# The taps of a depthwise 31x31 convolution as high and low halves in one line, loaded by one transfer a channel

## The chip, the cores and the metric

The kernel runs on the eight cores of one Trainium2 chip. Every core runs the same program on its own arrangement of the data, with no exchange between them. The metric is the device time of one execution, in microseconds, set by the slowest core.

## What is computed

Two blocks act on x of shape (16, 96, 56, 56). The change touches the first half of the first block, a layer norm over the channels followed by two depthwise convolutions, each with a batch norm whose statistics run over the whole batch:

```python
def _dw_conv_bn(x, w, gamma, beta):
    C = x.shape[1]; k = w.shape[-1]; p = k // 2
    y = conv_general_dilated(x, w, (1, 1), ((p, p), (p, p)), feature_group_count=C)
    mean, var = jnp.mean(y, axis=(0, 2, 3)), jnp.var(y, axis=(0, 2, 3))
    return (y - mean) * rsqrt(var + 1e-5) * gamma + beta
...
x = x + _dw_conv_bn(_ln_c(x), w_large, ...) + _dw_conv_bn(_ln_c(x), w_small, ...)   # 31x31 and 5x5, 96 channels
t = _to_tokens(x); t = t + ffn(_ln_t(t))           # binary weights, activations scaled by group
x = x + window_attention(_ln_c(x)); t = t + experts(_ln_t(t))   # 7x7 windows, 12 heads; 4 experts, top 2
```

## The kernel before

Because the batch norm needs the whole batch, each core convolves all 16 images for all 96 channels (`convolve`), keeps two images of its own, and then does the feed-forward block, the attention and the experts for those. `norm_statistics` runs first: it reads all of x in 24 chunks (`p_x_in`, 896 KB each) for mean and deviation of the layer norm, and in passing it writes the taps into lines.

The taps are float32 and are used as two float16 numbers, a high half and the low half that is left over; the products are high by high, high by low and low by high (L487, L488, L489). The 31x31 kernel becomes, for a channel, 5 x 3 matrices of 128x128, each a piece of a banded matrix that maps a tile of 8 rows and 16 columns of the image to another. To make them, VectorE lays the taps of a channel out in a line in which column j of the kernel begins at j times STEP (40 elements: 8 + 31 + 1), with zeros around. The lines of all channels go out to device memory, high halves in `lines[0]`, low halves in `lines[1]` (ACT's queue, in the chunk LINES_STORED). From there `load_taps` (L116) reads, for a half of a channel, 128 overlapping rows: partition (column c, row r) gets RUN = 1920 elements = 3840 bytes from element c x STEP + r on. That is one transfer of 480 KB a half, two a channel, into one of RING = 3 buffers `taps`. ACT spreads the high half into `p_matrices` (`spread_high`, L543), DVE the low half (`spread_low`, L614): each copies 5 x 48 runs of 8 elements, 16 bytes a run, one run a STEP. After both have been read, ACT issues the load for the channel three on (`load_next_taps`). The first three channels' taps are issued by SP at the end of `norm_statistics`.

SP's queue has all other transfers of the convolution, in the order of `staggered`, per pair of channels: the next x (`x_c`, 448 KB), eight moves of the halves of x into tiles (`tile_x`, L414, which the large matmuls read), eight moves of result rows (`p_y_rows`, L401, after ACT has copied them out of PSUM), and the 5x5 taps of the pair two on (`small_taps`, L127, 416 KB in rows of 832 bytes, issued once the small convolution of the pair that used the buffer is done). Every fourth pair there is a piece of x for the sum at the end. So the 16 DMA engines serve two queues: q1 of SP and q10 of ACT.

Per channel TensorE does 45 large and 15 small matmuls in a fixed order; it waits for both spreads, for `tile_x`, and for `small_taps` ahead of the small ones. In the experts, at the end of the kernel, `m_gates` loads one row of 6272 bytes from device memory into all of 96 partitions.

## Time and profile before

| what | us |
|---|---|
| three runs shown | 1832.16, 1843.14, 1997.81 |
| their median | 1843.14 |
| the profiled execution | 1831.23 |
| its span on core 7, the slowest | 1829.5 |
| its span on core 3, the fastest | 1801.4 |

The profile is one execution, seen core by core; times in it count from the first instruction of the core. A DMA engine is busy while it works on a packet, which here is one row of a transfer, and a share of 1.00 means that all 16 are busy all the time (it can pass 1 a little where packets overlap). The releaser behind an idle time is the event that ended it.

### The profile page before, as it was taken

To read this page: it belongs to the slowest core of one execution; us is meant where nothing else is said; L and a number is where in the kernel's file an instruction comes from. 1 tells how busy PE (TensorE), PEld (TensorE's weight loads), DVE (VectorE), ACT (ScalarE), POOL (GpSimd) and SP (SyncE) were. 2 spreads that over 40 slices of the span, in tenths; PEclk is the share of its full clock that TensorE was granted. 3 is DMA by queue.
4 is the path that set the end of the run, shared out by engine and by line. 5 is a ranking of instruction groups with operands and counts; after the bars stand their busy time and mean duration, and the time that the engine had idled before them with its cause. 6 is when DMAs were issued, how large, how long until landed. Compare 5 with 4: busy or idle time off the path is not lost. (4 is left out here: it accounts for less than half of the span.)

```text
span 1829.5 us, 35485 instructions; the slowest of 8 cores (1801.4 to 1829.5 us)
## 1 busy us (share of the span) xinstructions
PE 1560.8 (85%) x13050; PEld 1062.9 (58%) x13050; DVE 1317.0 (72%) x2484; ACT 1019.0 (56%) x1483; POOL 711.1 (39%) x794
## 2 busy tenths in 40 slices
PE   7749998899999999999688676638888886789998
PEld 3327776676777777777455233316666664656665
DVE  5975765577666666666489666668888786758887
ACT  3434544454555555555355354428777775557776
POOL 6630221221222222222386688824444444313333
PEclk9879999999999999999899788869888888569999
DMA  8789999999999999999200000000000000012221
GB/s 285 212 221 215 219 215 224 190 230 225 238 234 226 234 239 229 231 215 222 62 1 1 0 1 0 0 1 2 2 2 2 3 2 2 2 29 67 67 67 40
DMA packets 150205, 212.95 MB, mean 116 GB/s; under 512 B 63892, under 2 KB 112728, under 8 KB 149906
## 3 DMA queue, kind: packets, MB, share of 16 engines
q1 hardware_dynamic: 120632, 116.16, 26.5%
q10 hardware_dynamic: 29402, 94.53, 22.8%
q8 instruction: 105, 1.72, 0.4%
q14 instruction: 66, 0.54, 0.1%
HBM read 180.32 MB, written 3.80 MB: 101 GB/s over the span
## 5 line engine op out<-in xcount | busy, mean ns | idle before, releaser
L487 PE MATMUL p_large<-tile_x,p_matrices 128*128 128x240 f16 (+5 forms) x1440 | 426.2, 296 | 22.0 <-DMA tile_x<-p_pix_x 22.0
L488 PE MATMUL p_large<-tile_x,p_matrices 128*128 128x240 f16 (+5 forms) x1440 | 425.9, 296 | 0.0
L489 PE MATMUL p_large<-tile_x,p_matrices 128*128 128x240 f16 (+5 forms) x1440 | 425.6, 296 | 0.0
L467 POOL TENSOR_TENSOR x<-x,p_small_part 128x336 f32<-128x336 f32 x48 | 43.8, 913 | 598.5 <-ACT p_small_part L584 552.6
L543 ACT ACTIVATE p_matrices<-taps 128x1920 f16<-128x1920 f16 x96 | 172.3, 1795 | 35.9 <-issue 35.8
L487 PEld LDWEIGHTS p_large<-tile_x,p_matrices 128*128 128x128 f16 x1440 | 145.4, 101 | 71.3 <-issue 23.9
L1699 POOL TENSOR_TENSOR a_p_lo<-a_p_f,a_p_hi 128x384 f16<-128x384 f32 x128 | 114.1, 912 | 166.8 <-ACT a_p_f L1566 166.0
L489 PEld LDWEIGHTS p_large<-tile_x,p_matrices 128*128 128x128 f16 x1440 | 141.3, 98 | 49.3 <-issue 1.6
L488 PEld LDWEIGHTS p_large<-tile_x,p_matrices 128*128 128x128 f16 x1440 | 141.3, 98 | 48.5 <-issue 1.0
L620 DVE BATCH_NORM_STATS2 p_part<-p_y 128x6 f32<-128x448 f32 x96 | 60.2, 627 | 145.5 <-PE p_means L528 87.6
L2150 DVE TENSOR_TENSOR m_h_lo<-m_h,m_h_hi 128x1176 f16<-128x1176 f32 x64 | 129.0, 2016 | 32.5 <-ACT m_h_hi L2140 32.5
L487 PE MATMUL p_small<-p_pix_x,small_taps 128*128 128x336 f16 (+2 forms) x480 | 126.9, 280 | 19.6 <-DMA small_taps<-small_lines 19.6
L488 PE MATMUL p_small<-p_pix_x,small_taps 128*128 128x336 f16 (+2 forms) x480 | 134.4, 280 | 0.0
L561 ACT ACTIVATE p_y<-p_large 128x336 f32<-128x336 f32 x96 | 42.4, 442 | 153.4 <-PE p_large L489 153.4
L2170 POOL TENSOR_TENSOR x<-x,m_y 96x392 f32<-96x392 f32 x64 | 65.7, 1026 | 153.1 <-DVE m_y L2158 153.1
L489 PE MATMUL p_small<-p_pix_x,small_taps 128*128 128x336 f16 (+2 forms) x480 | 119.5, 280 | 0.0
L614 DVE COPY p_matrices<-taps 128x1920 f16<-128x1920 f16 x96 | 109.5, 1141 | 0.0
L1073 POOL TENSOR_SCALAR f_h<-f_h 128x420 f32<-128x420 f32 x42 | 94.6, 2252 | 38.2 <-DVE f_h_hi L1037 38.2
L572 ACT ACTIVATE p_y_small<-p_small,p_in_image 128x448 f32<-128x448 f32 x96 | 60.9, 635 | 81.4 <-PE p_small L489 81.3
L1017 ACT ACTIVATE f_h<-f_y,f_scale 128x1344 f32<-128x1344 f32 x42 | 57.9, 1381 | 76.4 <-POOL f_h_lo L1075 57.4
L584 ACT ACTIVATE p_small_part<-p_y_small,p_offset,p_gain 128x168 f32<-128x168 f32 x96 | 61.0, 691 | 69.2 <-DVE p_offset L658 69.1
L2136 ACT ACTIVATE m_h<-m_y 128x1176 f32<-128x1176 f32 x64 | 73.7, 1151 | 39.9 <-PE m_y L2111 39.8
(346 smaller groups left out, 4300.7 us busy)
## 6 DMA issues: line engine op xcount, KB each, us to landing
taps<-lines ACTq DMA_DIRECT2D x186, 480.0 KB, 9.3
p_x_in<-in_x_pix SPq DMA_DIRECT2D x24, 896.0 KB, 8.4
x_c<-in_x_pix SPq DMA_DIRECT2D x48, 448.0 KB, 11.0
small_taps<-small_lines SPq DMA_DIRECT2D x48, 416.0 KB, 9.1
tile_x<-p_pix_x SPq DMA_DIRECT2D x288, 56.0 KB
m_gates<-gates SPq DMA_DIRECT2D x16, 588.0 KB, 4.2
x<-in_x_rev SPq DMA_DIRECT2D x12, 672.0 KB, 10.8
p_y_rows<-p_y SPq DMA_DIRECT2D x288, 21.0 KB
```

Source lines behind the costliest of these rows:

```text
L487: pe.matmul(out, t_hi, hi, start=first, stop=False)
L488: pe.matmul(out, t_hi, lo, start=False, stop=False)
L489: return pe.matmul(out, t_lo, hi, start=False, stop=last)
L543: act.activation(spread_to(c, 0), every_shift(c, 0), ACT.Copy).then_inc(hi_spread, 1)
L572: act.activation(y_small[:, n % SMALL_PAIRS, v, :], small[:, c % 2, 0:COLS], ACT.Identity, scale=in_image[:, 0:1]).then_inc(small_copied, 1)
L584: act.activation(by_slot(small_part[:, n % PARTS, v, :]), slots, ACT.Identity, scale=gain[:, n % PARTS, 2 * v + 1:2 * v + 2], bias=offset[ ...
L614: dve.tensor_copy(spread_to(c, 1), every_shift(c, 1)).then_inc(lo_spread, 1)
L1073: pool.tensor_scalar(own(h, t % 2), own(h, t % 2), QMAX, None, ALU.min).then_inc(pool_clipped, 1)
L1699: pool.tensor_tensor(p_lo[:, u, bank].rearrange("p h q -> p (h q)"), p_f[:, u, bank], p_hi[:, u, bank].rearrange("p h q -> p (h q)"), ALU. ...
L2136: act.activation(h[:, u], y1[:, u, :, 0:TILE], ACT.Gelu, scale=1.0 / W_SCALE).then_inc(active[u], 1)
L2150: dve.tensor_tensor(h_lo[:, s % 4], h[:, u], h_hi[:, s % 4], ALU.subtract).then_inc(lo_made[u], 1)
L2170: pool.tensor_tensor(tile_of(T * i + v), tile_of(T * i + v), y[:, u, :], ALU.add).then_inc(added[u], 1)
```

## The change

High and low halves of a channel lie in one line, interleaved by columns: column j of the high half begins at j x STEP, of the low half LOW_AT = 40 elements further, and STEP is 80 now. RUN becomes 3840 elements, 7680 bytes, LINE 5048 elements. One transfer of 128 rows of 7680 bytes (960 KB) brings both halves of a channel. The spreads read their runs of 8 elements 80 elements apart, the low ones from LOW_AT on. The buffers keep their size. In `norm_statistics` one line tile takes the place of two, with one memset and one store for two; the store stands behind the low halves. Semaphore counts follow.

```diff
--- before.py
+++ after.py
@@ -34,7 +34,8 @@
 TR, TC = 8, 16
 RBLOCKS, CBLOCKS = HW // TR, 4
 BROW = RBLOCKS * B
-STEP = TR + KL + 1
+LOW_AT = TR + KL + 1
+STEP = 2 * LOW_AT
 LARGE_AT = TC * STEP + TR
 RUN = 3 * TC * STEP
 LINE = RUN + (TC - 1) * STEP + TR
@@ -116,9 +117,8 @@
 def load_taps(eng, lines, channel_buffers, c):
 
     (x_c, taps, small_taps, x_loaded, t_loaded, small_loaded) = channel_buffers
-    for half in range(2):
-        eng.dma_start(taps[c % RING][:, half, :], bass.AP(lines.tensor, lines.offset + (half * C + c) * LINE,
-                                                          [[STEP, TC], [1, TR], [1, RUN]])).then_inc(t_loaded[c % RING], 16)
+    eng.dma_start(taps[c % RING][:], bass.AP(lines.tensor, lines.offset + c * LINE, [[STEP, TC], [1, TR], [1, RUN]])
+                  ).then_inc(t_loaded[c % RING], 16)
 
 
 def load_small_taps(sp, small_lines, channel_buffers, n):
@@ -148,7 +148,7 @@
 
     FFN_TOTALS, ATTENTION_BIASES = 5, 16
 
-    LINES_STORED = 8
+    LINES_STORED, STORES = 8, 3
 
     PAIRED = 17
     with nc.cleanup_on_exit(), ExitStack() as ctx:
@@ -156,8 +156,7 @@
         sem = nc.alloc_semaphore
         wl = sb("p1_wl", [C, KL, KL])
         ws = sb("p1_ws", [C, KS, KS])
-        line_hi = sb("p1_line_hi", [C, LINE], F16)
-        line_lo = sb("p1_line_lo", [C, LINE], F16)
+        line = sb("p1_line", [C, LINE], F16)
         small_hi = sb("p1_small_hi", [C, SMALL_LINE], F16)
         small_lo = sb("p1_small_lo", [C, SMALL_LINE], F16)
         x_in = sb("p1_x_in", [PIX, XRING, CH, COLS])
@@ -191,7 +190,7 @@
                 sp.dma_start(x_in[:, n % XRING], x_pix[n]).then_inc(x_loaded[n % XRING], 16)
             for n in range(PLACES):
                 load_pair(sp, x_pix, channel_buffers, n)
-            sp.wait_ge(lines_stored, 64)
+            sp.wait_ge(lines_stored, 16 * STORES)
             for c in range(RING):
                 load_taps(sp, lines, channel_buffers, c)
             for n in range(SMALL_RING):
@@ -208,16 +207,15 @@
                 act.activation(x_sq[:, n % SQRING], x_in[:, n % XRING], ACT.Square).then_inc(squared, 1)
                 if n == LINES_STORED:
                     act.wait_ge(hi_made, 2)
-                    act.dma_start(lines[0], line_hi[:]).then_inc(lines_stored, 16)
                     act.dma_start(small_lines[:, 0], small_hi[:]).then_inc(lines_stored, 16)
                     act.wait_ge(lo_made, 2)
-                    act.dma_start(lines[1], line_lo[:]).then_inc(lines_stored, 16)
+                    act.dma_start(lines, line[:]).then_inc(lines_stored, 16)
                     act.dma_start(small_lines[:, 1], small_lo[:]).then_inc(lines_stored, 16)
                 if n == ATTENTION_BIASES + 2:
                     attention.copy(act)
                 if n == ATTENTION_BIASES + 5:
                     attention.place(act)
-            act.wait_ge(cleared, 5)
+            act.wait_ge(cleared, 4)
             act.wait_ge(stat, 4)
             act.activation(var[:], var[:], ACT.Sqrt, bias=eps[:, 0:1]).then_inc(dev_done, 1)
             attention.end(act)
@@ -254,20 +252,20 @@
         @block.vector
         def _(dve):
             dve.memset(total_sq[:], 0.0).then_inc(sums_cleared, 1)
-            for t in (line_hi, line_lo, small_hi, small_lo):
+            for t in (line, small_hi, small_lo):
                 dve.memset(t[:], 0.0).then_inc(cleared, 1)
             dve.memset(eps[:], LNC_EPS).then_inc(cleared, 1)
             dve.wait_ge(sums_cleared, 1)
 
             def taps_lines():
-                dve.wait_ge(cleared, 5)
+                dve.wait_ge(cleared, 4)
                 dve.wait_ge(w_loaded, 32)
-                kernels = ((wl, line_hi, line_lo, LARGE_AT, STEP, KL), (ws, small_hi, small_lo, SMALL_AT, PITCH, KS))
-                for w, hi, lo, at, pitch, k in kernels:
+                kernels = ((wl, line, line, LARGE_AT, LOW_AT, STEP, KL), (ws, small_hi, small_lo, SMALL_AT, 0, PITCH, KS))
+                for w, hi, lo, at, low, pitch, k in kernels:
                     dve.tensor_scalar(taps_of(hi, at, pitch, k), w[:], W_SCALE, None, ALU.mult).then_inc(hi_made, 1)
                 dve.wait_ge(hi_made, 2)
-                for w, hi, lo, at, pitch, k in kernels:
-                    dve.scalar_tensor_tensor(taps_of(lo, at, pitch, k), w[:], W_SCALE, taps_of(hi, at, pitch, k),
+                for w, hi, lo, at, low, pitch, k in kernels:
+                    dve.scalar_tensor_tensor(taps_of(lo, at + low, pitch, k), w[:], W_SCALE, taps_of(hi, at, pitch, k),
                                              ALU.mult, ALU.subtract).then_inc(lo_made, 1)
 
             between = {0: taps_lines, 2: lambda: ffn.first(dve), 4: lambda: attention.first(dve), FFN_TOTALS + 3: lambda: ffn.second(dve)}
@@ -370,8 +368,8 @@
 
         def every_shift(c, half):
 
-            whole = taps[c % RING][:, half, :]
-            return bass.AP(whole.tensor, whole.offset, [list(whole.ap[0]), [TR, 5], [STEP, 3 * TC], [1, TR]])
+            whole = taps[c % RING][:]
+            return bass.AP(whole.tensor, whole.offset + LOW_AT * half, [list(whole.ap[0]), [TR, 5], [STEP, 3 * TC], [1, TR]])
 
         def spread_to(c, half):
 
@@ -538,7 +536,7 @@
 
             def spread_high(c):
 
-                act.wait_ge(t_loaded[c % RING], 32 * (c // RING + 1))
+                act.wait_ge(t_loaded[c % RING], 16 * (c // RING + 1))
                 before(act, large_made, c - 1)
                 act.activation(spread_to(c, 0), every_shift(c, 0), ACT.Copy).then_inc(hi_spread, 1)
 
@@ -609,7 +607,7 @@
 
             def spread_low(c):
 
-                dve.wait_ge(t_loaded[c % RING], 32 * (c // RING + 1))
+                dve.wait_ge(t_loaded[c % RING], 16 * (c // RING + 1))
                 before(dve, large_made, c - 1)
                 dve.tensor_copy(spread_to(c, 1), every_shift(c, 1)).then_inc(lo_spread, 1)
 
@@ -2192,7 +2190,7 @@
 def program(nc, x_pix, x_rev, in_group, w_large, w_small, bn_scale, bn_shift, w1t, b1, w2t, b2, qkv_w, qkv_b, proj_w, proj_b,
             bias_table, rel_index, gate_w, gate_b, ew1, eb1, ew2, eb2, out):
     dram = lambda name, shape, dt=F32: nc.dram_tensor(name, shape, dt).ap()
-    lines = dram("lines", (2, C, LINE), F16)
+    lines = dram("lines", (C, LINE), F16)
     small_lines = dram("small_lines", (C, 2, SMALL_LINE), F16)
     bias_dram = dram("biases", (2 * HEADS, WTOK * WTOK), F16)
     gate_dram = dram("gates", (TILES, EXPERTS, TILE))
@@ -2225,7 +2223,7 @@
         tile_x = right("tile_x", [PIX, RING, CBLOCKS, 2, 2, BROW], F16)
         tiles_set = nc.alloc_semaphore("tiles_set")
         channel_buffers = (right("x_c", [PIX, PLACES, 2, COLS], F32),
-                           [right(f"taps{u}", [PIX, 2, RUN], F16) for u in range(RING)],
+                           [right(f"taps{u}", [PIX, RUN], F16) for u in range(RING)],
                            [right(f"small_taps{u}", [PIX, 4, SMALL_RUN], F16) for u in range(SMALL_RING)],
                            [nc.alloc_semaphore(f"x_loaded{u}") for u in range(PLACES)],
                            [nc.alloc_semaphore(f"t_loaded{u}") for u in range(RING)],
```

## Rows read from the trace of the kernel before

**Rows 1.** The cores: span, and mean granted TensorE clock.

```profile
core 0: 1807.7 us, clock 0.909
core 3: 1801.4 us, clock 0.908
core 7: 1829.5 us, clock 0.905
```

**Rows 2.** The page's slices: 40 of 45.7 us each, tenths; GB/s moved.

```profile
PEclk9879999999999999999899788869888888569999
DMA  8789999999999999999200000000000000012221
GB/s 285 212 221 215 219 215 224 190 230 225 238 234 226 234 239 229 231 215 222 62 1 1 0 1 0 0 1 2 2 2 2 3 2 2 2 29 67 67 67 40
```

**Rows 3.** Core 7 by windows: us, busy us and instructions by engine, PEclk, DMA share, GB/s.

```profile
325.00:350.00 25.00, 18.13 (x125) 12.37 (x123) 11.54 (x25) 8.40 (x12) 3.70 (x6) 0.86 0.89 157
600.00:700.00 100.00, 100.00 (x795) 73.29 (x794) 68.58 (x150) 53.73 (x78) 23.13 (x38) 1.00 1.01 234
```

**Rows 4.** Core 7, tile small_taps: ns min/median/max, first and last start; waits in us, times.

```profile
L487 PE MATMUL p_small<-p_pix_x,small_taps x480: 206/306/556, 138.7 to 899.3; 128*128 128x336 f16 x64, 128*128 128x96 f16 x64, 128*128 128x448 f16 x32
...
  DMA small_taps<-small_lines: 41.1, 14
...
  PE p_small L487: 19.6, 7
...
DMA to landing us min/median/max: 5.2/9.1/19.4
```

**Rows 5.** Core 7 in order of time: start us, us, idle before and its releaser.

```profile
284.50 0.56 SPq L127 DMA_DIRECT2D small_taps<-small_lines  x1
...
300.84 0.55 PE L487 MATMUL p_small<-p_pix_x,small_taps 128*128 128x448 f16 x1 [5.67 <-DMA small_taps<-small_lines]
```

**Rows 6.** Core 3 (first) and core 0, tile small_taps: the same matmul row.

```profile
L487 PE MATMUL p_small<-p_pix_x,small_taps x480: 206/306/353, 136.9 to 869.3; 128*128 128x336 f16 x64, 128*128 128x96 f16 x64, 128*128 128x448 f16 x32
...
L487 PE MATMUL p_small<-p_pix_x,small_taps x480: 206/306/362, 144.1 to 876.9; 128*128 128x336 f16 x64, 128*128 128x96 f16 x64, 128*128 128x448 f16 x32
```

**Rows 7.** Core 7, groups of 130 to 900 us: count, busy us, mean ns, idle before.

```profile
L543 ACT ACTIVATE p_matrices<-taps 128x1920 f16<-128x1920 f16 x95 | 170.6, 1795 | 35.9 <-issue 35.8
...
L614 DVE COPY p_matrices<-taps 128x1920 f16<-128x1920 f16 x95 | 108.4, 1141 | 0.0
```

**Rows 8.** Core 7, DMA queue q10 (ACT) of 450 to 600 us: packets, MB, share of 16 engines.

```profile
q10 hardware_dynamic: 5552, 18.93, 52.7%
```

**Rows 9.** Core 7, DMA queue q1 (SP) of 106 to 118 us.

```profile
q1 hardware_dynamic: 783, 2.62, 97.5%
```

**Rows 10.** Core 7, DMA queue q1 (SP) of 20 to 40 us: p_x_in.

```profile
q1 hardware_dynamic: 887, 5.61, 79.8%
```

**Rows 11.** Core 7, DMA queue q1 (SP) of 1628 to 1634 us: m_gates.

```profile
q1 hardware_dynamic: 224, 1.20, 68.0%
```

**Rows 12.** The page's DMA issues: queue, count, KB each, us to landing.

```profile
taps<-lines ACTq DMA_DIRECT2D x186, 480.0 KB, 9.3
p_x_in<-in_x_pix SPq DMA_DIRECT2D x24, 896.0 KB, 8.4
...
m_gates<-gates SPq DMA_DIRECT2D x16, 588.0 KB, 4.2
```

**Rows 13.** Core 7, tile taps: ACT's DMA instructions, ns min/median/max.

```profile
L120 ACTq DMA_DIRECT2D taps<-lines x186: 522/573/1531, 129.3 to 868.6; - x186
```

**Rows 14.** Core 7, start of the convolution in order of time.

```profile
99.48 5.18 SPq L120 DMA_DIRECT2D taps<-lines  x6
...
123.92 5.77 SPq L414 DMA_DIRECT2D tile_x<-p_pix_x  x8
...
131.50 0.53 PE L487 MATMUL p_large<-tile_x,p_matrices 128*128 128x448 f16 x1 [22.02 <-DMA tile_x<-p_pix_x]
```

**Rows 15.** Core 7, DMA issues by line: the store of the low halves.

```profile
lines<-p_line_lo ACTq DMA_DIRECT2D x1, 474.0 KB, 7.3
```

## The prediction

> **What bounds the kernel now.** I read the cores first: the slowest, core 7, spans 1829.5 us, core 0 1807.7 and core 3 1801.4 [rows 1]. The profiled execution took 1831.23 us, so 1.7 us lie around the span. In the forty slices, the first twenty (0 to some 900 us) are the statistics and the convolution, and in them the DMA engines are as good as always busy at 190 to 240 GB/s [rows 2]. The change touches only this part, so its bound is read there.
>
> In the windows of core 7, TensorE is busy for all of 600 to 700 us at a full clock, while the DMA share is 1.01, DVE is busy for 69% and ACT for 54%; from 325 to 350 us it is busy for 18.13 of 25 us and its granted clock is 0.86 [rows 3]. So there are two bounds close together: TensorE sets the pace, and the DMA engines have no room left; where they slip, TensorE waits. For what it waits stands with the tile of the 5x5 taps: 41.1 us in 14 waits on small_taps, where the weight load and the matmul behind it are both counted; the matmuls' part is 19.6 us in 7 [rows 4]. One such wait in order of time: SP issues the load at 284.50 us, the matmul that needs it starts at 300.84 us after 5.67 us of idling, 16.3 us after the issue [rows 5]. The same row's median landing is 9.1 us and the longest 19.4 [rows 4].
>
> What the stalls cost in all comes from the first and last matmul of that tile: 138.7 to 899.3 = 760.6 us on core 7, 136.9 to 869.3 = 732.4 on core 3, 144.1 to 876.9 = 732.8 on core 0 [rows 4, 6]. Over 95 channels 732.4 is 7.7 us a channel. Core 7 thus loses 760.6 - 732.4 = **28.2 us** to waits and to the lower clock behind them. No engine on any core waits for the taps themselves: ACT's and DVE's spreads of the taps have no DMA named as their releaser; before ACT's stands "issue", its own DMA instructions [rows 7]. So whatever the change gives, it gives through the room that it makes for the transfers of SP.
>
> **The change part by part.** *One transfer for two.* Per channel an engine of the 16 moves 16 rows of 3840 bytes; it will move 8 of 7680. The bytes stay the same. What a row costs now: from 450 to 600 us the ACT queue's packets took 52.7% of 16 x 150 us = 1265 us, and 18.93 MB are 4930 rows of 3840, so 257 ns a row [rows 8]; 16 of them are 4.1 us of the 7.7. At 106 to 118 us the taps are on SP's queue and nearly alone: 97.5% of 16 x 12 us for 2.62 MB, 682 rows' worth, is 274 ns [rows 9]. So a row's time comes from the row itself, not from sharing the engine.
>
> For a row of 7680 bytes the trace has nothing. **Upper bound** twice the present row, 514 ns, nothing saved. **Lower bound** from the rows of p_x_in, 896 KB over 128 partitions = 7168 bytes: 79.8% of 16 x 20 us for 5.61 MB, 783 rows, is 326 ns [rows 10, 12], 349 at 7680 bytes. Between them lie the rows of m_gates, 6272 bytes (588 KB over 96 partitions): 68.0% of 16 x 6 us for 1.20 MB, 191 rows, is 342 ns [rows 11, 12], 418 at 7680. I take **418 ns**, because these rows, like the taps, are read from one short stretch of memory by all partitions at once, where each row of p_x_in has a stretch of its own. It saves 8 x (514 - 418) = 0.77 us of each engine's 7.7 us per channel, so the share falls from 1.0 to 0.9; by the bounds, to 0.83 or not at all.
>
> *Where that goes.* TensorE has no more than its stalls to give back. With a tenth of the engines' time free I expect core 7 to run like cores 0 and 3: 28.2 us less. Then core 0 is the slowest, which has its 1807.7 us with hardly a stall, because it enters the convolution some 5 us later than core 7 (144.1 against 138.7) [rows 4, 6], and the change does nothing there. So 1807.7 + 1.7 = 1809.4, and I add 3 us for one stall of the middling kind that stays (half of the 5.67 above): **1812 us**. The median shown, 1843.14, lies 12 us over the profiled execution and the lowest run, 1832.16, 1 us; I read this as stalls that differ from run to run, and since they are what goes, I let 1812 stand for the median too.
>
> *ACT's queue.* One DMA instruction of 573 ns in the median [rows 13] goes per channel, 96 x 0.57 = 55 us of ACT. Nobody waits for it: ACT's work between is released by TensorE, and ACT is busy 54% [rows 3]. Without that cover ACT would have had to be the bound. Worth nothing on the path.
>
> *The spreads.* ACT's copy of 1920 elements (1795 ns) and DVE's (1141 ns) read runs of 16 bytes, 80 bytes apart so far and 160 after [rows 7]. I take no change. Bounds: nothing, or in the worst case twice the time, +1.1 us of DVE's 5.3 busy us in 7.7 and +1.8 of ACT's 4.1 [rows 3]; both still fit under 7.7, so the price is nothing either way, save that DVE's low halves come later.
>
> *The start.* SP issues three taps transfers instead of six (5.18 us now), so the first small_taps go out 2.6 us earlier. TensorE's first convolution matmul, at 131.50, waited for tile_x, whose moves SP only issues from 123.92 on [rows 14]; the earlier issue ends long before. Nothing.
>
> *Storing the lines.* One transfer instead of two, after the low halves. They land in the first 60 us (7.3 us for the later one) [rows 15]; SP's wait for them stands ahead of the taps at 99.48 [rows 14] and is passed long before. One memset of DVE for two, at the start of the span: nothing.
>
> At this point a rule of the Trainium skill speaks for more. "DMA: Bandwidth & Descriptors", section "Rules for kernel authors", wants transfers of 1 MiB and more and small ones coalesced; by the fixed 2.0 us of a DMA in its section on the anatomy of one (fitted on another path of issue), one transfer fewer a channel would be an estimated 192 us in all, if each were awaited. The trace disagrees for this kernel, as nothing waits for the taps' landing of 9.3 us [rows 7, 12]. The sum above does not use it.
>
> **The rivals.** *The rows cost by the byte.* If a 7680-byte row takes the 514 ns of two, the share stays at 1.0, the stalls stay, and the time is that of the runs shown, 1831 to 1843; centre 1837. For it: 257 and 274 ns, with and without a second queue, look like a rate of some 15 bytes per ns and not like a fixed price. Against it: the longer rows run at 18 to 22 [rows 8 to 11].
>
> *Longer rows push SP's rows back.* This one ends slower. The load of small_taps is 416 KB in rows of 832 bytes, 32 per engine, and its median landing of 9.1 us [rows 4] is 284 ns a row, that is about one taps row of 257 ns in between and 27 of its own. If an engine takes turns, one row of ACT's queue and one of SP's, then with 7680-byte rows the landing becomes 32 x (418 + 27) = 14.2 us, or 17.3 with 514. In the wait above TensorE came by less than 16.3 us after the issue; it decides from (16300 / 32) - 27 = 482 ns. At 514 that is 1.0 us on each of 47 pairs of channels, times 28.2 / 19.6 for the clock behind the waits, 68 us: 1812 + 68 = **1880 us**. Against it: per pair the taps have only 16 long rows on an engine, not 32, so the turns run out and 32 x 27 + 16 x 514 ns is the same 9.1 us as now. Turn-taking by packets is what the Trainium skill has ("DMA: Bandwidth & Descriptors", section "Queues, rings and completion order"); no row here shows single turns.
>
> **How the numbers follow.** The stalls go: 0.52, 1803 (all cores like core 3) to 1825, likeliest 1812. By the byte: 0.36, 1828 to 1846. Longer rows push back: 0.10, 1846 to 1890. Something else, 0.02. The range 1803 to 1848 leaves out nearly the whole third case and a few per cent at the lower edge. Over 2% is about what a measurement of this kernel can tell from no change: below 1806 lies a good fifth of the first case, 0.12; above 1880 some 0.07; within, 0.81.
>
> **What would show it.** Right: the taps' transfers are 960 KB with rows of 7680 bytes, the ACT queue's time over those rows gives some 420 ns, the DMA share from 600 to 700 us falls to about 0.9, SP's transfers land sooner, core 7's first to last small matmul takes under 740 us, and the cores' spans close up at 1800 to 1810. Wrong in its first step: 514 ns and a share of 1.0. Wrong in its second: the share falls and TensorE still waits for small_taps, that is, SP's own issuing sets their time. Wrong in sign: small_taps lands later than 9.1 us in the median and the waits grow. Longer spreads would show in their own rows.

## The result, and the profile after

The changed kernel takes 1872.01 us in the median (1862.97 to 1877.70, four runs), the kernel before 1837.65 beside it. The ratio is 1.0238, 95% interval 1.0189 to 1.0286: **slower by 2.4%**, clear of no change but not of 2%, where 1812 us was forecast and 1803 to 1848 given as the range. (On this chip the cores of one die run slower in some executions of any kernel; ratios and intervals leave such runs out, medians and ranges do not, and where too few others were left the lowest run stands in place of a ratio.) The profiled execution took 1862.97 us.

The cores after, against [rows 1]: all eight are long now, 1842.9 to 1861.2, where before only some were.

```profile
core 0: 1850.1 us, clock 0.903
core 3: 1859.5 us, clock 0.900
core 7: 1861.2 us, clock 0.903
```

The page's slices after, against [rows 2]: the DMA engines are about as busy as before through the convolution and for part of a slice longer (the twentieth has 6 tenths instead of 2); they move fewer bytes a second in most of it.

```profile
DMA  8689999999999999999600000000000000012221
GB/s 281 226 200 215 225 206 218 220 201 205 233 223 214 197 222 198 229 221 214 139 4 1 1 1 1 1 0 2 2 2 2 2 2 2 1 29 65 66 66 40
```

Core 7 after by windows, against [rows 3] (us, busy us and instructions of PE, PEld, DVE, ACT, POOL, then granted clock, DMA share, GB/s). From 600 to 700 us TensorE is no longer busy throughout, 91.51 of 100 us. The DMA share has not fallen to the 0.9 that would have meant free room: it is 0.97, and the engines move 211 GB/s instead of 234.

```profile
600.00:700.00 100.00, 91.51 (x702) 65.71 (x700) 60.52 (x136) 49.43 (x70) 22.35 (x36) 0.97 0.97 211
```

Core 7 after, the tile small_taps, against [rows 4] (ns min/median/max, first and last start; then waits in us and their number; the changed file is two lines shorter here, so L485 is the L487 of before). First to last small matmul is 141.5 to 935.3 = 793.8 us, where it was 760.6. The matmuls' own waits went from 19.6 us in 7 to 42.1 in 12. On this core the median landing is hardly other (8.6 for 9.1), the longest is 23.9 for 19.4.

```profile
L485 PE MATMUL p_small<-p_pix_x,small_taps x480: 206/306/556, 141.5 to 935.3; 128*128 128x336 f16 x64, 128*128 128x96 f16 x64, 128*128 128x448 f16 x32
...
  DMA small_taps<-small_lines: 87.7, 25
...
  PE p_small L485: 42.1, 12
...
DMA to landing us min/median/max: 4.0/8.6/23.9
```

The other cores agree on the span: 774.0 to 793.8 us on all eight, against 732.4 to 760.6 before. They do not agree on the landing: its median rose on five of the eight and fell on three, from 6.0 to 12.2 us before to 8.1 to 11.8 after; on core 3 it went from 6.5 to 11.7.

One wait after, SP's queue on core 7 in order of time (start us, us, what). The piece of x that comes every fourth pair goes out at 351.14, eight result rows behind it, and the small taps at 358.00, in an issue that itself takes 5.55 us. Of the core's 12 waits, six come behind such a piece of x, and they make 36.9 of the 42.1 us.

```profile
351.14 0.55 SPq L425 DMA_DIRECT2D x<-in_x_rev  x1
351.79 6.16 SPq L399 DMA_DIRECT2D p_y_rows<-p_y  x8
358.00 5.55 SPq L127 DMA_DIRECT2D small_taps<-small_lines  x1
```

TensorE of the same core: the matmul that needs them starts 18.8 us after the start of that issue, having idled 5.52 us.

```profile
376.78 0.55 PE L485 MATMUL p_small<-p_pix_x,small_taps 128*128 128x448 f16 x1 [5.52 <-DMA small_taps<-small_lines]
```

The spreads, core 7 after, against [rows 7]: 1797 and 1140 ns, as before.

```profile
L541 ACT ACTIVATE p_matrices<-taps 128x1920 f16<-128x1920 f16 x96 | 172.5, 1797 | 2.8
...
L612 DVE COPY p_matrices<-taps 128x1920 f16<-128x1920 f16 x96 | 109.5, 1140 | 0.0
```

**The row's price.** Core 7's ACT queue of 450 to 600 us after, against [rows 8] (packets, MB, share of 16 engines): 56.1% of 16 x 150 us for 18.53 MB is 72.7 us of an engine per MB, 558 ns for 7680 bytes.

```profile
q10 hardware_dynamic: 2709, 18.53, 56.1%
```

SP's queue of 105 to 111 us, where the taps are nearly alone, against [rows 9]: 97.1% of 16 x 6 us for 1.30 MB is 551 ns, twice the 274 of before to within 1%. With both queues at work the long row costs a little more than two short ones, 558 against 2 x 257 here.

```profile
q1 hardware_dynamic: 194, 1.30, 97.1%
```

For all kernels below I compare one stretch of one core, 200 to 800 us of core 4. The engine time per MB is share x 16 x 600 us / MB. Before:

```profile
q10 hardware_dynamic: 21894, 74.76, 53.7%
q1 hardware_dynamic: 89764, 62.98, 45.5%
```

After:

```profile
q10 hardware_dynamic: 10413, 71.13, 53.1%
q1 hardware_dynamic: 84408, 59.13, 48.5%
```

The taps went from 69.0 to 71.7 us per MB, 265 ns a row of 3840 bytes to 550 a row of 7680. SP's transfers, which the change did not touch, went from 69.4 to 78.7, 13% more. Both queues together move 130.3 MB in this stretch instead of 137.7.

### The profile page after: what moved, and what is told of

Read it like the earlier page. It is cut to its first block and busy times, and to the rows that moved or that the text cites. A ratio compares the mean times of both kernels' runs of the same rounds, so it can differ in the third digit from the quotient of the medians.

```text
span 1861.2 us, 35387 instructions; the slowest of 8 cores (1842.9 to 1861.2 us)
## 1 busy us (share of the span) xinstructions
PE 1566.1 (84%) x13050; PEld 1063.9 (57%) x13050; DVE 1305.4 (70%) x2483; ACT 1020.1 (55%) x1483; POOL 711.7 (38%) x794
## 5 line engine op out<-in xcount | busy, mean ns | idle before, releaser
L485 PE MATMUL p_large<-tile_x,p_matrices 128*128 128x240 f16 (+5 forms) x1440 | 427.5, 297 | 27.4 <-DMA tile_x<-p_pix_x 27.4
L487 PE MATMUL p_large<-tile_x,p_matrices 128*128 128x240 f16 (+5 forms) x1440 | 426.6, 296 | 0.0
L485 PEld LDWEIGHTS p_large<-tile_x,p_matrices 128*128 128x128 f16 x1440 | 146.1, 101 | 77.3 <-issue 29.9
L541 ACT ACTIVATE p_matrices<-taps 128x1920 f16<-128x1920 f16 x96 | 172.5, 1797 | 2.8
L487 PEld LDWEIGHTS p_large<-tile_x,p_matrices 128*128 128x128 f16 x1440 | 141.6, 98 | 50.1 <-issue 2.4
L485 PE MATMUL p_small<-p_pix_x,small_taps 128*128 128x336 f16 (+2 forms) x480 | 129.7, 285 | 42.1 <-DMA small_taps<-small_lines 42.1
L486 PE MATMUL p_small<-p_pix_x,small_taps 128*128 128x336 f16 (+2 forms) x480 | 137.1, 286 | 0.0
L487 PE MATMUL p_small<-p_pix_x,small_taps 128*128 128x336 f16 (+2 forms) x480 | 122.5, 286 | 0.0
L612 DVE COPY p_matrices<-taps 128x1920 f16<-128x1920 f16 x96 | 109.5, 1140 | 0.0
```

Of the source, the lines that this page charges most:

```text
L485: pe.matmul(out, t_hi, hi, start=first, stop=False)
L486: pe.matmul(out, t_hi, lo, start=False, stop=False)
L487: return pe.matmul(out, t_lo, hi, start=False, stop=last)
L541: act.activation(spread_to(c, 0), every_shift(c, 0), ACT.Copy).then_inc(hi_spread, 1)
L612: dve.tensor_copy(spread_to(c, 1), every_shift(c, 1)).then_inc(lo_spread, 1)
```

## The experiments

The theory at the outset was A: a long row that overlaps its neighbours costs the DMA engines more than two short ones. The rivals were that the interleaved layout is slow to spread (B), that SP's rows wait their turn behind longer rows (C), and that rows are slow because all engines read the same few KB (D). Every pattern below is that of the taps' load; where "the taps are other numbers" is said, the convolution's result is another, with the same work.

| kernel | a channel's transfers and rows | median us | ratio (95%) | taps, us per MB | SP, us per MB | first to last small matmul, us |
|---|---|---|---|---|---|---|
| before | 2 of 128 x 3840, 16 blocks | 1837.65 | 1 | 69.0 | 69.4 | 732.4 to 760.6 |
| after | 1 of 128 x 7680, 16 blocks | 1872.01 | 1.0238 (1.0189 to 1.0286) | 71.7 | 78.7 | 774.0 to 793.8 |
| e1 | 2 of 128 x 3840, 16 blocks | 1817.03 | 0.9919 (0.9882 to 0.9957) | 70.7 | 67.7 | 732.4 to 742.6 |
| e2 | 4 of 128 x 1920, 16 blocks | lowest 1812.68 | - | 69.4 | 64.4 | 732.4 to 739.7 |
| e3 | 1 of 128 x 7680, even | lowest 1807.93 | - | 48.7 | 63.7 | 732.4 to 736.8 (cores 4 to 7) |
| e4 | 2 of 128 x 3840, even | 1807.18 | 0.9873 (0.9806 to 0.9940) | 47.5 | 69.6 | 732.5 |
| e5 | 2 of 64 x 7680, 8 blocks | 2248.08 | 1.2286 (1.2236 to 1.2335) | 69.5 | 82.2 | 1114.0 to 1166.5 |
| e6 | as e5, two copies | 2240.13 | 1.2218 (1.2159 to 1.2278) | 67.6 | 82.7 | 1092.3 to 1162.5 |
| e7 | as e1, small taps first | 1818.25 | 0.9923 (0.9889 to 0.9956) | 70.4 | 74.7 | 732.4 to 739.2 |
| e8 | as before, lines adjacent | 1822.75 | 0.9938 (0.9911 to 0.9964) | 71.6 | 69.1 | 732.5 to 743.0 |
| e9 | 1 of 128 x 7680, even 40 bytes | 1808.05 | 0.9890 (0.9843 to 0.9938) | 49.6 | 63.3 | 732.4 to 739.4 |
| e10 | 1 of 256 x 3840, even 40 bytes | 1806.02 | 0.9882 (0.9836 to 0.9927) | 47.1 | 70.8 | 732.4 to 736.5 |
| e11 | 1 of 128 x 7680, even 1280 bytes | 1806.74 | 0.9894 (0.9855 to 0.9934) | 48.7 | 69.9 | 732.4 to 738.9 |
| e12 | as e2, small taps first | 1808.49 | 0.9899 (0.9865 to 0.9934) | 65.7 | 74.1 | 732.4 to 734.5 |
| e13 | 1 of 128 x 7680, 16 blocks | 1872.56 | 1.0192 (1.0088 to 1.0295) | 71.5 | 77.2 | 772.2 to 796.2 |
| e14 | 1 of 128 x 7680, even 42 bytes | 1808.50 | 0.9847 (0.9735 to 0.9960) | 51.1 | 57.8 | 732.4 to 732.5 |
| e15 | 1 of 128 x 7680, 16 blocks | 1883.51 | 1.0167 (1.0043 to 1.0290) | 71.9 | 76.7 | 764.2 to 793.8 |
| e16 | 1 of 128 x 7680, even 2 bytes | 1805.37 | 0.9844 (0.9777 to 0.9912) | 46.9 | 60.3 | 732.4 to 732.5 |
| e17 | 1 of 128 x 7680, 64 blocks | 1808.53 | 0.9875 (0.9796 to 0.9955) | 52.3 | 59.1 | 732.4 to 732.5 |
| e18 | 2 of 64 x 7680, 16 blocks | 1864.46 | 1.0193 (1.0134 to 1.0253) | 70.6 | 80.8 | 768.2 to 797.0 |

"Even" means that the source counts its rows in one dimension, each a fixed step from the last; "blocks" that it counts them in two, as the taps must be (16 blocks of 8 rows, 160 bytes and 2 bytes apart after the change).

**e1: the new layout, two transfers of its first and its second half of columns.**

```diff
-    eng.dma_start(taps[c % RING][:], bass.AP(lines.tensor, lines.offset + c * LINE, [[STEP, TC], [1, TR], [1, RUN]])
-                  ).then_inc(t_loaded[c % RING], 16)
+    piece = RUN // 2
+    for k in range(2):
+        eng.dma_start(taps[c % RING][:, k * piece:(k + 1) * piece],
+                      bass.AP(lines.tensor, lines.offset + c * LINE + k * piece,
+                              [[STEP, TC], [1, TR], [1, piece]])).then_inc(t_loaded[c % RING], 16)
```

> The changed lines, layout and spreads, but each channel's taps come by two transfers of 128 rows of 3840 bytes, the first and the second half of the columns. Theory A (a row of 7680 bytes costs an engine more than two of 3840, 549 ns against 2 x 262, and the saturated DMA engines pass that on to TensorE): a row is back at some 262 ns and the time near that of before, 1830 to 1845. Theory B (the interleaved layout is what is slow to read or to spread, whatever the row): rows of about 275 ns, time as after the change, 1862 to 1878. Theory C (SP's short rows are pushed back in turns by longer ones): as A in time, with small_taps landing as before.

It is faster than either kernel, 0.9919, and faster than any of the three theories had it. So the interleaved lines and their spreads are not at fault (B falls), and the shorter rows take the loss away. Core 4, ACT's and SP's queue, 200 to 800 us:

```profile
q10 hardware_dynamic: 22429, 76.59, 56.4%
q1 hardware_dynamic: 90976, 64.08, 45.2%
```

The taps' rows are hardly cheaper by the byte than in the changed kernel (70.7 against 71.7 us per MB), which is not what A said; it is SP's that are, 67.7 against 78.7. The short rows spare the other queue.

**e2: four transfers of 1920-byte rows** (RUN // 4, range(4)).

> The same with four transfers of 1920-byte rows a channel. Theory A: per byte no dearer than 3840 (some 131 ns a row), so 1805 to 1845, unless four DMA instructions a channel on ACT's queue hold ACT up (4 x 0.57 = 2.3 of 7.7 us, which its idle time covers). Theory B: 1862 to 1878. Theory C: shorter turns let SP's rows through sooner, so faster than before the change, 1803 to 1820, with small_taps landing in the median well under 8 us.

The lowest run is 1812.68. The profile goes on in e1's direction and as C expected: SP's transfers cost 64.4 us per MB, and small_taps lands after 5.8 to 6.8 us in the median of each core.

**e3: rows of 7680 bytes from places of their own** (the taps are other numbers).

```diff
+    apart = (C * LINE - RUN) // (PIX - 1)
+    eng.dma_start(taps[c % RING][:], bass.AP(lines.tensor, lines.offset, [[apart, PIX], [1, RUN]])).then_inc(...)
```

> The changed kernel, but partition p reads its row of 7680 bytes from a place of its own in the lines (7570 bytes from the last one) and not from the channel's line, so that rows hardly overlap; the convolution's taps are other numbers. Theory D (taps rows are slow because all 16 engines read the same few kilobytes at once): 300 to 400 ns a row, DMA share clearly under 1.0, no waits for small_taps, 1800 to 1815. If the row's length alone is at fault: 540 to 560 ns and 1862 to 1878.

Core 4, ACT's queue, 200 to 800 us: 48.7 us per MB, 374 ns a row. SP's rows are not pushed back by these long rows (63.7 us per MB, and small_taps lands after 5.2 to 6.2 us in the medians), so a row's length alone does not do what C said.

```profile
q10 hardware_dynamic: 11232, 76.68, 38.9%
```

**e4: the kernel before with its 3840-byte rows from places of their own** (the taps are other numbers; the same step in both transfers).

> The kernel before, with rows of 3840 bytes likewise read from places of their own (3790 bytes apart); the taps are other numbers. Theory D: 150 to 200 ns a row, share under 1.0, 1800 to 1815. Without D: 262 ns and 1830 to 1845. Together with the run of long rows apart it tells what a row's length costs when rows do not meet: by D nothing.

Its ratio is 0.9873, and the convolution takes 732.5 us on every core. Rows of 3840 cost 182 ns, 47.5 us per MB: apart, the length of a row makes no difference, and both lengths cost a third less than the taps' own rows. This looked like theory D.

**e5: two transfers again, each of 64 partitions with 7680-byte rows.**

```diff
+    rows = PIX // 2
+    for k in range(2):
+        eng.dma_start(taps[c % RING][k * rows:(k + 1) * rows, :],
+                      bass.AP(lines.tensor, lines.offset + c * LINE + k * TC // 2 * STEP,
+                              [[STEP, TC // 2], [1, TR], [1, RUN]])).then_inc(t_loaded[c % RING], 16)
```

> The changed kernel, with a channel's taps in two transfers again, but split by partitions: 64 rows of 7680 bytes each. Theory A (the length of a row that overlaps its neighbours is what costs) expects what the changed kernel shows: a ratio near 1.02 to the kernel before, rows of some 545 ns, 780 to 795 us from the first to the last small matmul. The rival T (one large transfer instead of two is what costs, whatever its rows are) expects what the two transfers of 3840-byte rows showed: a ratio near 0.99, and 733 to 741 us.

Neither came: 2248 us, 1.2286. The DMA slices of core 4, 450 to 600 us in forty parts, show why: in many of them half of the engines' time is used and no more, where the changed kernel has nines.

```profile
DMA  8998455555963499855545897536997555558884
```

From 200 to 800 us of this core more than 8 rows of the taps are under way together for 8 us in all, where the changed kernel has 307 us of that: a transfer of 8 blocks occupied 8 engines. As a test of A against T it is void. **e6**, with a second copy of the lines for the second transfer (lines of two copies, one more store, `(k * C + c) * LINE`), fell into the same hole.

> As the kernel with two transfers of 64 rows of 7680 bytes, but the lines are stored twice, and the second transfer reads the second copy, 970 KB away: rows are as long, and only 64 instead of 128 of them lie over one another. Theory D (a row is slow because many rows of the same few KB are read at the same time) expects rows between the 353 to 389 ns of rows apart and the 547 ns of 128 rows on one place, say 450 to 500, the convolution 10 to 45 us shorter than with one copy, and some 5 us lost ahead of it on the second copy's store. If only the length counts, rows stay at some 545 ns and the convolution as long as with one copy.

Its rows take 519 ns (67.6 us per MB) and it takes 2240 us; since one transfer occupies 8 engines, it does not tell whether 128 rows on one place matter.

**e7: e1 with the small taps issued ahead of the result rows.**

```diff
-                          (end_of_pair(move_rows), MOMENTS), (end_of_pair(load_next_small_taps), MOMENTS)])
+                          (end_of_pair(load_next_small_taps), MOMENTS), (end_of_pair(move_rows), MOMENTS)])
```

> The faster kernel with two transfers of 3840-byte rows in the new layout, with one swap in SyncE's order: the next pair's small taps are issued ahead of the pair's result rows, not behind them. Theory Q (what stalls TensorE is small taps that queue behind other rows of SyncE's queue) expects no wait for small taps on any core, 732 to 733 us from the first to the last small matmul on all, and a time of 1800 to 1812 us. The rival S (the DMA engines are short of time, and what is brought forward only pushes something else back) expects the wait to come up at another tile, above all tile_x, and a time within 5 us of 1817.

0.9923 beside e1's 0.9919. On four cores the waits are gone, but core 2 still idles 3.5 us for small taps, core 3 2.6 us for small taps and 1.7 for tile_x, and the time is what S expected, within 5 us of e1's. With short rows the order within SP's queue is not where time is left; with long ones it was not tried.

**e8: the kernel before with a channel's high and low line next to each other** (lines of shape (C, 2, LINE)).

> The kernel before with one thing changed: the high and the low line of a channel lie next to each other in the scratch memory (10 KB apart) instead of 970 KB apart. Its rows, transfers, spreads and instructions are those of the kernel before. If the 0.8% that two transfers of the new layout gained over the kernel before come from where the two rows lie, the ratio is near 0.99. If they come from the spread's pattern or from chance in how the cores' transfers meet, it is within 0.997 to 1.003.

0.9938, interval 0.9911 to 0.9964: a small gain, between the two expectations, and overlapping e1's interval. So a part of e1's lead over the kernel before, perhaps all of it, comes from where the lines lie. How that works stays open: the taps cost 71.6 us per MB here and 69.0 before.

**e9, e10, e11: one transfer a channel, rows at an even step** (the taps are other numbers): 40 bytes and 7680-byte rows; the same read as two rows of 3840 bytes; 1280 bytes.

```diff
+    eng.dma_start(taps[c % RING][:], bass.AP(lines.tensor, lines.offset + c * LINE // 2, [[20, PIX], [1, RUN]])).then_inc(...)     # e9
+    eng.dma_start(<taps as p k e>, bass.AP(lines.tensor, lines.offset + c * LINE // 2, [[20, PIX], [piece + 64, 2], [1, piece]]))  # e10
+    eng.dma_start(taps[c % RING][:], bass.AP(lines.tensor, lines.offset + c * LINE // 2, [[640, PIX], [1, RUN]])).then_inc(...)    # e11
```

> The changed kernel, but the 128 rows of 7680 bytes start at an even 40 bytes from each other (the taps are other numbers), so that they lie over one another within 12.8 KB. It is the control for the next run. Theory A (a long row that overlaps its neighbours costs more than two short ones) expects what the changed kernel shows: rows of some 545 ns, 505 us of engine time for SyncE's queue, a convolution of 775 to 795 us, a ratio of 1.02.

> As the run ahead of it, still one transfer per channel, but each of its 128 rows is read as two rows of 3840 bytes with 128 bytes left out between them (the taps are other numbers). The number of transfers is thus one, as in the changed kernel, and the rows are as short as in the kernel before. Theory A expects rows of 255 to 270 ns, a convolution of 732 to 745 us and a ratio near 0.99. The rival T (one transfer instead of two or four is what costs, the length of its rows is not) expects as the run ahead: 1.02.

> The changed kernel with its 128 rows of 7680 bytes 1280 bytes from each other (the taps are other numbers), so that a row lies over six on either side instead of over all. If the slowness grows with the number of rows over one place (theory D), rows take 353 to 420 ns, near those that lie apart, and the convolution 732 to 735 us. If any overlap does it, rows stay near 545 ns.

The control e9 was to be as slow as the changed kernel, and it is as fast as rows apart: 0.989. Core 4 of e9, ACT's queue, 200 to 800 us: 49.6 us per MB, though all rows lie within 12.8 KB.

```profile
q10 hardware_dynamic: 11088, 75.70, 39.1%
```

With that **theory D falls**, and A as far as it blamed the overlap. e10 and e11 fit (47.1 and 48.7 us per MB) but, without a slow control, say nothing for A against T. What was left of the taps' own pattern: starts at any even byte (O), eight rows at nearly the same place (E), or that rows are counted in two dimensions (G).

**e13 to e16** tell these apart (the taps are other numbers in each); the sources, in place of `[[STEP, TC], [1, TR], [1, RUN]]` (e13 and e14 begin at `c * LINE // 2`):

```diff
+    [[STEP, TC], [32, TR], [1, RUN]]     # e13: 16 blocks, rows of a block 64 bytes apart
+    [[21, PIX], [1, RUN]]                # e14: even step of 42 bytes
+    [[STEP, TC], [0, TR], [1, RUN]]      # e15: 16 blocks, the 8 rows of a block start at the same byte
+    [[1, PIX], [1, RUN]]                 # e16: even step of 2 bytes
```

> The changed kernel with its source in the same three dimensions (16 blocks 160 bytes apart, 8 rows each), but the 8 rows of a block start 64 bytes apart instead of 2 (the taps are other numbers). Theory G (three dimensions make the rows slow) expects the changed kernel's rows of some 545 ns and a ratio of 1.02. Theories O (starts that are no multiple of 8 bytes) and E (eight rows that begin at nearly the same place) both expect rows of 350 to 415 ns, a convolution of 732 to 739 us and a ratio of 0.99.

> The changed kernel with 128 rows of 7680 bytes that start 42 bytes apart instead of the 40 of the fast run (the taps are other numbers), so that the starts are at even bytes of all kinds. Theory O (odd starts) expects rows of some 545 ns and 1.02; theories E (nearly the same place) and G (three dimensions) expect 350 to 415 ns and 0.99, as with 40 bytes.

> The changed kernel, but the 8 rows of a block start at the very same byte, blocks 160 bytes apart as before (the taps are other numbers): every start is a multiple of 32 bytes. Theory E (rows that begin at nearly the same place) expects rows of some 545 ns or more and 1.02 or above; theory O (odd starts) expects 350 to 415 ns and 0.99.

> The changed kernel, but all 128 rows start 2 bytes from each other (the taps are other numbers): within 256 bytes instead of 2.4 KB. If it is closeness of the starts that slows rows (theory E), they are slower than the changed kernel's 547 ns, and the time is above 1872 us. If it is odd starts (theory O), they are as slow, some 545 ns, with a ratio near 1.02. Theory G (three dimensions) expects 350 to 415 ns and 0.99.

Core 4, ACT's queue, 200 to 800 us, of e13:

```profile
q10 hardware_dynamic: 10367, 70.75, 52.7%
```

Of e14:

```profile
q10 hardware_dynamic: 11232, 76.68, 40.8%
```

Of e15:

```profile
q10 hardware_dynamic: 10584, 72.20, 54.1%
```

Of e16:

```profile
q10 hardware_dynamic: 11232, 76.68, 37.5%
```

The two with 16 blocks take 549 and 552 ns a row and lose 1.9 and 1.7%; the two with an even step take 392 and 361 and gain 1.5 and 1.6%, even where all 128 rows begin within 256 bytes. O and E fall, **G is borne out**: for the price of a row it does not matter how its rows lie over one another, but how the source counts them.

**e17 and e18** ask what of it: 64 blocks of 2 rows (`[[STEP, 64], [32, 2], [1, RUN]]`, from `c * LINE // 2`), and e5 with 16 blocks of 4 instead of 8 of 8 (`[[STEP, TC], [1, TR // 2], [1, RUN]]`, from `c * LINE + k * TR // 2`); the taps are other numbers in both.

> The changed kernel with its 128 rows of 7680 bytes counted as 64 blocks, 160 bytes apart, of two rows 64 bytes apart (the taps are other numbers). Theory G1 (a row index in two dimensions is slow as such) expects rows of some 545 ns and a ratio of 1.02. Theory G2 (rows are slow where a block of eight goes to one DMA engine, so that each of the 16 engines fills eight neighbouring partitions) expects rows of 350 to 420 ns and 0.985 to 0.99, as with rows in one dimension.

> Two transfers of 64 rows of 7680 bytes per channel, as in the run with halves by partitions, which took 2248 us with 8 rows of the taps' queue under way at a time, but each counted as 16 blocks of 4 rows instead of 8 blocks of 8 (the taps come into other partitions). Theory H (the outermost dimension is what is dealt out to the DMA engines: 8 blocks feed 8 of them) expects 16 rows under way and a ratio of 0.98 to 1.04. If it is the 64 rows or the 64 partitions that halve the engines, the ratio stays near 1.22.

Core 4 of e17, ACT's queue, 200 to 800 us:

```profile
q10 hardware_dynamic: 11232, 76.68, 41.8%
```

Core 4 of e18:

```profile
q10 hardware_dynamic: 11429, 70.26, 51.7%
```

e17 is fast, 402 ns a row and 0.9875, so it is not two dimensions as such (G1) but the division into sixteen blocks, as G2 expected. Its reason, eight neighbouring partitions for each engine, is not shown, and e18's blocks have four rows and are as dear (542 ns). e18 loses 1.9% and not 22%: with 16 blocks all engines work, so it was the 8 blocks that halved them in e5 (H). And it gives the test that e5 failed to give: two transfers with 7680-byte rows are as slow as one (1.0193 beside 1.0238), two with 3840-byte rows in the same 16 blocks are not (e1). So two transfers for one (T) do not take the loss away; **within 16 blocks it goes with the length of the rows**. Two things were not tried by themselves: e18's transfers fill 64 partitions each and not 128, and no run reads short rows in 16 blocks by one transfer.

**e12: e2 with the small taps first**, a candidate that computes the whole reference.

> The kernel with four transfers of 1920-byte rows, with the small taps issued ahead of the result rows as well; it computes the whole reference. The four transfers left 817 to 873 us of engine time on the two queues where the kernel before had 872 to 921; if it is this sum that decides, the convolution takes 732 to 735 us on every core, and the time is 1800 to 1812 us, a ratio of 0.98 to 0.99. If the issues on ScalarE's queue (four of some 620 ns per channel) come to matter instead, the spreads run late, and it is above the two transfers' 1817.

It comes to 1808.49 us, 0.9899 (0.9865 to 0.9934), and no core waits for small taps at all; none takes more than 2.1 us over the 732.4. First to last small matmul on core 4, the tile's row,

```profile
L487 PE MATMUL p_small<-p_pix_x,small_taps x480: 206/306/353, 139.4 to 873.1; 128*128 128x336 f16 x64, 128*128 128x96 f16 x64, 128*128 128x448 f16 x32
```

is 733.7 us. It has the lowest ratio of the versions that compute the whole reference; its interval overlaps those of e1 and e7.

## Why the prediction was wrong

**The bound was read rightly.** Two bounds close together, TensorE and the DMA engines, with every slip of the engines turned into waits for small_taps: in each kernel whose taps cost 47 to 52 us per MB the convolution takes some 732.4 us on most or all cores, the value read from core 3 [rows 6]. Where they cost more the waits are there, fewer of them in e1, e2, e7 and e8, with one exception: e12, at 65.7, waits for small taps on no core.

**The first step failed: the row of 7680 bytes at 418 ns.** It takes 550. Taken nearly alone it is twice the 3840-byte row to within 1% (551 and 2 x 274), so there was nothing to save: the price of a row is by the byte, as the first rival had it, and 0.77 us a channel of room never came. Beside SP's transfers it is even above the 514 ns that I gave as the upper bound. The choice of the value is what was wrong. I took the rows of m_gates because, like the taps, they are read by all partitions from one short stretch. e9, e14 and e16 show that this likeness has no weight: rows from one short stretch run at 47 to 51 us per MB. What sets the taps apart, in the kernel before already, are their 16 blocks, and e4 and e10, with 182 and 181 ns for 3840 bytes instead of 265, show that these cost the kernel before a third of its taps' engine time. Neither of the rows that I compared with could show that.

The rivals' own mechanism has to be judged beside their times. *By the byte* was right on the row and wrong on the time: 1828 to 1846 is missed by 26 us. *Longer rows push SP's rows back* gave 1880, near the 1872 measured, and its direction is right: SP's transfers are what pays, with 13% more engine time per MB, and e1 and e18 speak for it that this goes with the length of the taps' rows. The forecast's sum had put this at nothing, and here it went wrong in its sign. The rival's reason is not shown. By turns, one row of each queue, the median landing of small_taps would have risen to 17 us; over the eight cores it is 8.1 to 11.8, later than before on five cores and sooner on three. On core 7 the loss came in the long landings, 23.9 us against 19.4, where the piece of x and the result rows stand ahead. Nor is it reading device memory alone that gets dearer: the rows of tile_x, 896 bytes moved from one buffer of the core to another, took 58 ns in the mean before, 69 after and 43 to 49 in the kernels with even rows or 64 blocks (packets of core 4's trace, 200 to 800 us). SP's time per MB does not settle the run's time by itself either: e7 and e12, with the small taps first, have 74.7 and 74.1 and few or no waits. With even rows the length of a row is not seen in the time at all: e9 and e10 are 0.9890 and 0.9882. Why long rows in 16 blocks burden the other queue stays open.

**The second step,** that room in the engines takes the stalls away, is right as a mechanism and had no room to work on: e4 took the taps to 47.5 us per MB and all cores to 732.5 us and to spans of 1795 to 1805, about what 1812 stood for.

**The third, the parts priced at nothing:** ACT's queue, the spreads (1797 and 1140 ns) and the store hold. The start does not quite: the first small matmul of core 7 starts at 141.5 instead of 138.7, of core 3 at 140.4 instead of 136.9, some 3 us that the sum lacks. On core 7 they come between the statistics and the convolution: VectorE idles 5.70 us before its first instruction of the convolution, at 121.57 us, where it was 1.21, at 119.34, both times until TensorE's queue released it. What held that queue was not tried.

An e5 transfer with 8 blocks had 8 rows under way at a time, an e18 transfer with 16 blocks up to 16 and a few more. The Trainium skill, "DMA: Bandwidth & Descriptors", section "Why a DMA increments its semaphore by 16 and not by 1", has it that a transfer runs on the largest number of engines up to 16 that divides the slowest dimension of its source and its destination; by that e5 gets 8 and e18 16, and the traces agree. Rows dealt out as 16 blocks cost 66 to 72 us per MB, as 128 single rows 47 to 51, as 64 pairs 52. The same page of the Trainium skill, section "The descriptor swizzle", says that in a transfer over 128 partitions an engine's eight rows go to two groups of four partitions that share a port of SBUF. If 16 blocks of eight rows give an engine eight neighbouring partitions instead, two engines meet at a port; that would be a reason for the price, and no run here shows ports, so it is argued and not shown.

## What to carry to other kernels

Before one long transfer takes the place of two, look at how its source counts its rows: in these runs the outermost dimension set how many DMA engines worked and what a row cost. 16 blocks of rows cost this kernel 1.4 to 1.5 times as much per byte as single rows or pairs of them, while 8 blocks left half of the engines idle. When two queues share busy engines, judge a longer row by what it does to the other queue's transfers, not by its own rate. And price an unknown row by rows whose access pattern has the same shape, not by rows that lie in a similar place.

## What the runs showed of the hardware

- Rows of 3840 and 7680 bytes cost the same by the byte, 47.1 and 49.6 us of an engine per MB at an even step (e10, e9): nothing is gained by the doubled length.
- 128 overlapping rows whose starts lie within 256 bytes (e16, 361 ns) are read as fast as 128 rows in places of their own (e3, 374 ns).
- ACT's instruction for a channel's one transfer takes 326 to 329 ns in the median with rows counted in one dimension (e3, e9, e11, e14, e16) and 521 to 527 with rows counted in two (after, e13, e15, e17), and this goes another way than the rows' price: e17's takes 521, and its rows are cheap. Core 4, tile taps, ACT's instructions of e14:

```profile
L120 ACTq DMA_DIRECT2D taps<-lines x93: 326/328/359, 128.1 to 839.4; - x93
```

Of e17:

```profile
L120 ACTq DMA_DIRECT2D taps<-lines x93: 520/521/595, 128.6 to 839.8; - x93
```
